# 640 tokens projected first, the other blocks between the gate/up steps; weights cast straight into one ring

**Profiler page.** How to read it: one execution, slowest core, us unless ns; L and a number is a source line. 1 busy time by engine, 2 the same in 40 slices (tenths; PEclk the granted TensorE clock), 3 DMA queues, 4 the chain that set the end, 5 groups by cost and what they waited for, 6 DMA issues and landing times.

```text
span 1641.4 us, 26953 instructions; the slowest of 8 cores (1619.9 to 1641.4 us)
## 1 busy us (share of the span) xinstructions
PE 1432.8 (87%) x7394; PEld 602.8 (37%) x7394; DVE 930.3 (57%) x1578; ACT 776.6 (47%) x2442; POOL 763.1 (46%) x1324
## 2 busy tenths in 40 slices
PE   2878352309999999999999999999999999999998
PEld 1334121103444443444444434444433444444443
DVE  1755242215777776566666665666666566666521
ACT  2222101005767665555656555655655555555520
POOL 1644342214555676544444665444456654444531
PEclk9898676758999999999999999999999999999999
DMA  9679989993447497644345886433377934333543
GB/s 214 146 142 171 193 147 134 113 135 94 104 124 179 116 255 191 184 98 124 101 91 145 242 211 150 120 91 102 92 209 187 246 98 116 91 91 71 157 140 122
DMA packets 254725, 235.39 MB, mean 143 GB/s; under 512 B 182769, under 2 KB 208754, under 8 KB 254066
## 3 DMA queue, kind: packets, MB, share of 16 engines
q1 hardware_dynamic: 248960, 206.10, 50.5%
q0 software_dynamic: 4672, 25.99, 12.1%
q10 hardware_dynamic: 946, 1.58, 0.4%
HBM read 190.85 MB, written 44.56 MB: 143 GB/s over the span
## 4 chain that ended last, share of the span: by engine, by line
PE 77%; DMA 11%; SPq 7%; issue 2%; DVE 1%; POOL 1%; ACT 1%; ACTq 0%; POOLq 0%; DVEq 0%
PE ps L638 41%; PE ps L655 20%; PE ps L669 7%; PE ps L606 5%; DMA scr_q<-eo 4%; SPq L350 4%; PE ps L562 3%; DMA bo_sb<-bout 2%; PE ps L623 2%; DMA xrow<-x_ffn 2%; SPq L394 2%; DMA tab_sb<-tab 2%; SPq L355 1%; DMA xn_fm<-xr 1%; DMA dT<-d_sb 0%
## 5 line engine op out<-in xcount | busy, mean ns | idle before, releaser
L638 PE MATMUL ps<-xn_fm,wgu 128*128 128x512 bf16 x3072 | 699.2, 380 | 33.0 <-DMA xn_fm<-xr 33.0
L873 ACT ACTIVATE p_sb<-ps,negm 128x256 bf16<-128x256 f32 x1024 | 475.7, 478 | 420.2 <-DVE negm L734 387.1
L501 POOL TENSOR_SCALAR p_sb<-p_sb,rz 128x256 bf16<-128x256 bf16 x512 | 247.6, 484 | 537.3 <-DVE rz L739 537.3
L638 PEld LDWEIGHTS ps<-xn_fm,wgu 128*128 128x128 bf16 x3072 | 285.1, 98 | 400.1 <-issue 84.1
L734 DVE TENSOR_REDUCE negm<-ps 128x4 f32<-128x1024 f32 x256 | 312.5, 1221 | 206.4 <-PE ps L606 206.1
L655 PE MATMUL ps<-h_sb,wd_sb 128*128 128x512 bf16 x1536 | 351.9, 380 | 0.0
L503 POOL TENSOR_SCALAR p_sb<-p_sb,rz,lamt 128x256 bf16<-128x256 bf16 x512 | 293.4, 573 | 0.0
L562 PE MATMUL ps<-xna,w_pair 128*128 128x512 bf16 (+1 forms) x720 | 157.2, 384 | 117.4 <-DVE r L725 115.4
L861 ACT ACTIVATE th<-ps,zbias 128x512 f32<-128x512 f32 x256 | 176.5, 689 | 129.7 <-PE ps L655 69.3
L873 ACT ACTIVATION_READ_ACCUMULATOR p_sb<-ps,negm 128x1 f32 x1024 | 214.0, 209 | 0.0
L655 PEld LDWEIGHTS ps<-h_sb,wd_sb 128*128 128x128 bf16 x1536 | 143.7, 98 | 181.9 <-issue 19.5
(11 more groups left out here) (50 smaller groups left out, 586.6 us busy)
## 6 DMA issues: line engine op xcount, KB each, us to landing
wgu<-scr_gu SPq DMA_DIRECT2D x96, 512.0 KB, 3.8
wd_sb<-scr_wd SPq DMA_DIRECT2D x43, 768.0 KB, 6.0
xrow<-x_ffn SPq DMA_DIRECT2D x32, 512.0 KB, 5.5
xt<-x_res SPq DMA_DIRECT2D x64, 256.0 KB, 3.8
out<-xt SPq DMA_DIRECT2D x64, 256.0 KB, 3.2
scr_gu<-wgu_i POOLq DMA_DIRECT2D x24, 512.0 KB, 9.8
xrow<-x_attn SPq DMA_DIRECT2D x17, 512.0 KB, 13.5
scr_q<-eo SPq DMA_DIRECT2D x128, 64.0 KB, 7.1
```

Source lines behind the costliest of these rows:

```text
L501: e.tensor_scalar(p_sb[r][:, h, 0, :], p_sb[r][:, h, 0, :], rz[:, r, 2 * h:2 * h + 1], CY, ALU.mult, ALU.mult)
L638: ins = e.matmul(ring_bank(RB[b][0]), wgu[i % 3][:, 8 * up + k, :], xn_fm[:, k, 512 * half:512 * half + 512], start=(k == 0), stop=(k == 7))
L873: ins = e.activation(p_sb[u % 4][:, h, p, :], score_ps(u)[:, h, p, :], AF.Exp, bias=negm[:, u % 4, i:i + 1], scale=1.0, accum_out=zs[:, u ...
```

**Old kernel.**

| | before |
|---|---|
| time, median of 3 runs | 1638.06 us (1635.45 to 1638.22) |
| span of the profiled execution | 1641.4 us (slowest of 8 cores, 1619.9 to 1641.4) |
| PE busy | 1432.8 us (87%) |
| DVE, ACT, POOL busy | 930.3, 776.6, 763.1 us |
| DMA | 235.39 MB, mean 143 GB/s |
| PE's longest waits | projections for VectorE 115.4 us in 10 waits; transposes for ScalarE 35.6 us in 6; first gate/up step for its rows 33.0 us |
| TensorE clock, 300 to 350 us | 0.56 of full speed |

**Computes.**

```python
def reference(x, Wq1, Wq2, Wk1, Wk2, Wv, Wout, bout, lq1, lk1, lq2, lk2, w_gate, w_up, w_down):
    # x (2, 16384, 1024) float32; E=1024, H=16 heads, G=2 key heads, W=256, D=64; int32 FFN weights
    xn = _layernorm(x)
    q1, q2 = rope(xn @ Wq1), rope(xn @ Wq2)            # 16 heads of 64
    k1, k2, v = rope(xn @ Wk1), rope(xn @ Wk2), xn @ Wv   # 2 heads of 64
    lam = clip(exp(lq1 @ lk1) - exp(lq2 @ lk2) + 0.8, 0.1, 0.9)
    # windows of 256 tokens at a stride of 128; softmax in each window
    a = softmax(q1w @ k1w.T / 8) @ vw - lam * softmax(q2w @ k2w.T / 8) @ vw
    a = a.reshape(windows * 256, E)[:16384]
    s = a @ Wout + bout
    gate, up = xn @ (w_gate / 127).T, xn @ (w_up / 127).T        # 3072 wide
    g = _silu((_silu(gate) * up) @ (w_down / 127).T)
    return x + s * g
```

**Modification.** 640 tokens (a block of 512 and one of 128) are projected ahead of group 0. The blocks 1 to 3 of 512 tokens are projected between gate/up steps 4 to 20 of groups 0 to 2, and their rows are turned by DMA transposes and not by TensorE. Rotation multiplies each of the two halves with cosine and sine in one instruction and adds with one instruction. A ring of four `wgu` tiles takes 123 tiles in order of use: in groups 0 and 1 GpSimd's queue casts int32 weights straight into the tile, and group 1 stores each tile to DRAM; groups 2 and 3 load these copies. The weights of the projections inside the groups are cast again into the same ring, 9 tiles a group. The first 64 attention units are spread over group 0's gate/up beats. Buffers move: the late projection's tiles lie over the tiles of the down part.

```diff
+JORD = [8, 0, 4, 1, 5, 2, 6, 3, 7]
+def _beats():
+    out, gs, ds = [], [], []
+    for j in JORD:
+        out += [("P", 0, j, 0), ("P", 0, j, 1), ("S", 0, j, 0)]
+    out += [("V", 0, 0, 0), ("W", 0, 0, 0)]
+    for g in range(4):
+        gs.append(len(out))
+        for m in range(24):
+            for h in range(2):
+                out += [("G", g, m, h), ("U", g, m, h)]
+            if g < 3 and m % 2 == 0 and 4 <= m <= 20:
+                j = JORD[(m - 4) // 2]
+                out += [("P", g + 1, j, 0), ("P", g + 1, j, 1)]
+            if g < 3 and m == 5:
+                out.append(("V", g + 1, 0, 0))
+        ds.append(len(out))
...
 def ub(u):
-    return (15 * u) // 8 if u < 64 else 121 + (5 * (u - 64)) // 2
+    if u < 64:
+        return GS[0] + 5 + 2 * u
+    if u < 192:
+        return GS[0] + 134 + (11 * (u - 64)) // 4
+    return GS[0] + 486 + (5 * (u - 192)) // 2
...
+for _t in range(NT):
+    if _t >= 4:
+        (CAST_AT if WT[_t][2] else FETCH_AT).setdefault(WT[_t - 4][7] + (2 if WT[_t][2] else 1), []).append(_t)
+    if WT[_t][4]:
+        KEEP_AT.setdefault(WT[_t][6] + 1, []).append(_t)
+CONV_AT = {GS[0] + 6 + 12 * m: m for m in range(8)}
...
-        wgu = [sb(f"wgu{i}", [128, 16, 128], BF16) for i in range(3)]
+        wgu = [sb(f"wgu{i}", [128, 16, 128], BF16) for i in range(4)]
...
-                    for a in range(4):
-                        src = eo[i % 3][32 * a:32 * a + 32, :, 0:tn]
-                        if j < 8:
...
+                    if j < 8:
+                        e.dma_start(out=scr_q[j, :, :, tb:tb + tn], in_=eo[i % 3][:, :, 0:tn]).then_inc(s_eo[i % 3], 16)
...
+                def fetch_weights(t):
+                    key, x, _, _, _, _, _, _ = WT[t]
+                    kept = WT[WT_OF["gu", 1, key[2]]]
+                    e.wait_ge(s_ws[kept[1]], 16 * kept[5])
+                    e.wait_ge(s_ff, FFN_OF(WT[t - 4][7]) + 1)
+                    if WT[t - 4][4]:
+                        e.wait_ge(s_ws[x], 16 * WT[t - 4][5])
+                    e.dma_start(out=wgu[x][:], in_=scr_gu[key[2]]).then_inc(s_wl[x], 16)
+                def keep_weights(t):
+                    key, x, _, n, _, _, _, _ = WT[t]
+                    e.wait_ge(s_wc[x], 16 * n)
+                    e.dma_start(out=scr_gu[key[2]], in_=wgu[x][:]).then_inc(s_ws[x], 16)
...
+                def cast_weights(t):
+                    key, x, _, _, _, _, _, _ = WT[t]
+                    if t >= 4:
+                        e.wait_ge(s_ff, FFN_OF(WT[t - 4][7]) + 1)
+                        if WT[t - 4][4]:
+                            e.wait_ge(s_ws[x], 16 * WT[t - 4][5])
+                    src = wgu_i[key[2]] if key[0] == "gu" else wqk[key[2]]
+                    e.dma_start(out=wgu[x][:].rearrange("p (x a) b -> p x (a b)", x=4),
+                                in_=src.rearrange("p (x k) -> p x k", x=4),
+                                max_dma_last_dim=2048).then_inc(s_wc[x], 16)
...
-                    e.tensor_tensor(eo[i % 3][:, 0, 0:tn], r12[i % 2][:, 0, 0:tn], r12[i % 2][:, 1, 0:tn],
-                                    ALU.subtract)
-                    e.tensor_tensor(eo[i % 3][:, 1, 0:tn], r34[i % 2][:, 0, 0:tn], r34[i % 2][:, 1, 0:tn],
+                    e.tensor_tensor(eo[i % 3][:, :, 0:tn], r_e[i % 2][:, :, 0:tn], r_o[i % 2][:, :, 0:tn],
                                     ALU.add).then_inc(s_rq, 1)
...
+                def project(b):
+                    _, blk_, j, o = BEATS[b]
+                    take_bank(RB[b][0])
+                    if blk_ == 0:
+                        w, src = w_pair[j], xna0
+                        if o == 0:
+                            e.wait_ge(s_wp[j], 16)
+                            e.wait_ge(s_ax, 5)
+                    else:
+                        _, x, _, n, _, _, _, _ = WT[WT_OF["p", blk_, j]]
+                        w, src = wgu[x][:].rearrange("p (k o) c -> p k o c", o=2), xna
...
+                    for k in range(8):
+                        ins = e.matmul(ring_bank(RB[b][0]), w[:, k, o, :], src[:, k, 0:512],
+                                       start=(k == 0), stop=(k == 7))
...
+                def rope(b):
+                    _, blk_, j, o = BEATS[b]
+                    i = ROT_OF[b + 1 - o]
+                    e.wait_ge(s_ff, FFN_OF(b) + 1)
...
+                    src = ring_bank(RB[b][0]).unsqueeze(1).to_broadcast([128, 2, 512])
+                    turn((r_o if o else r_e)[i % 2][:], src, tab_sb[:, 1 - o:3 - o, :], j).then_inc(s_dr, 1)
```

More of the change, by code:

```diff
@@ L37 @@
[L37 to L61, removed]
@@ L64 @@
[L64 to L87, removed]
@@ L90 @@
[L90 to L101, removed]
+NR = 49
+TB = lambda blk: 0 if blk == 0 else 640 + 512 * (blk - 1)
+CH0 = lambda blk: 0 if blk == 0 else 5 + 4 * (blk - 1)
+JORD = [8, 0, 4, 1, 5, 2, 6, 3, 7]
@@ new lines, in _beats @@
+def _beats():
[14 more added lines that the diff above has]
+        ds.append(len(out))
+        for h in range(2):
+            for i in range(8):
+                m = i if h == 0 else 7 - i
+                out += [("D0", g, m, h), ("D1", g, m, h), ("D2", g, m, h), ("O", g, m, h)]
+    return out, gs, ds
@@ L102 @@
+BEATS, GS, DS = _beats()
 NB = len(BEATS)
+POS = {bt: b for b, bt in enumerate(BEATS)}
 NU = 256
@@ L126, in _tenants @@
             ring.append(("a", q + 1))
-        if b < NB and BEATS[b][0] in ("G", "U", "D0", "O"):
+        if b < NB and BEATS[b][0] in TENANTS:
             by_beat[b] = (len(ring), ffn)
@@ L142, with _rot_span, _store_counts @@
 O_OF = {b: i for i, b in enumerate(O_B)}
-GB = lambda i: 160 * (i // 24) + 4 * (i % 24)
-FFN_OF = lambda b: RB[b][1]
+ROT_B = [b for b in range(NB) if BEATS[b][0] == "S" or (BEATS[b][0] == "P" and BEATS[b][3] == 1)]
+ROT_OF = {b: i for i, b in enumerate(ROT_B)}
+NROT = len(ROT_B)
+ROTS_THROUGH = [18, 27, 36, 45]
+def _rot_span(i):
+    kind, blk, j, _ = BEATS[ROT_B[i]]
+    return (j, 512, 128) if kind == "S" else (j, TB(blk), 512)
+def _store_counts():
+    tot, out = [0, 0, 0], []
+    for i in range(NROT):
+        tot[i % 3] += 16 * (8 if _rot_span(i)[0] == 8 else 1)
+        out.append(list(tot))
+    return out
@@ new lines, with _rows @@
+EO_TOT = _store_counts()
+K_ROTS = {BEATS[b][1] if BEATS[b][0] == "P" else -1: ROT_OF[b] for b in ROT_B if BEATS[b][2] == 8}
+def _rows():
+    seq, at = [], []
+    for i in range(5):
+        seq.append(("A", i))
+        at.append(None)
+    for i in range(8):
+        seq.append(("F", i))
+        at.append(None)
+    for g in range(4):
+        if g < 3:
+            for i in range(4):
+                seq.append(("A", 5 + 4 * g + i))
+                at.append(GS[g] + (-2 if g == 0 else -8) + 4 * i)
+        if g < 3:
+            for i in range(8):
+                seq.append(("F", 8 * (g + 1) + i))
+                at.append(DS[g] - 6 + 7 * i)
+    return seq, at
@@ new lines, with _row_slots @@
+ROWS, ROW_AT = _rows()
+SEQ_OF = {r: s for s, r in enumerate(ROWS)}
+LOAD_AT, STAT_AT, NORM_AT, TR_AT = {}, {}, {}, {}
+for _s in range(5, NR):
+    _r = 3 * (_s - 5) - 1 if _s < 13 else ROW_AT[_s]
+    LOAD_AT[max(_r, 0)] = _s
+    STAT_AT[_r + 3] = _s
+    NORM_AT[_r + 4] = _s
+    TR_AT[_r + 6] = _s
+def _row_slots():
+    held, slots, nth, prev = {}, [], [], []
+    for s in range(NR):
+        x = s % 6 if s < 13 else s % 2
+        slots.append(x)
+        prev.append(held[x][0] if x in held else None)
+        held[x] = (s, held[x][1] + 1 if x in held else 1)
+        nth.append(held[x][1])
+    return slots, nth, prev
@@ new lines, with _weight_tiles @@
+XS, XN, XPREV = _row_slots()
+XT_N = []
+for _s in range(NR):
+    XT_N.append(sum(1 for k in range(5, _s + 1) if k % 2 == _s % 2))
+XT_UP = lambda s, par: 16 * sum(1 for k in range(5, s + 1) if k % 2 == par)
+def _weight_tiles():
+    found = {}
+    for b, bt in enumerate(BEATS):
+        if bt[0] in ("G", "U"):
+            key = ("gu", bt[1], bt[2])
+        elif bt[0] == "P" and bt[1] >= 1:
+            key = ("p", bt[1], bt[2])
+        else:
+            continue
+        first, _ = found.get(key, (b, b))
+        found[key] = (first, b)
+    tiles = sorted(found, key=lambda k: found[k][0])
+    casts, loads, stores = [0] * 4, [0] * 4, [0] * 4
+    rows = []
+    for t, key in enumerate(tiles):
+        x = t % 4
+        cast = key[0] == "p" or key[1] < 2
+        if cast:
+            casts[x] += 1
+        else:
+            loads[x] += 1
+        keep = key[0] == "gu" and key[1] == 1
+        if keep:
+            stores[x] += 1
+        rows.append((key, x, cast, (casts if cast else loads)[x], keep, stores[x], found[key][0], found[key][1]))
+    return rows
@@ L147, in _down_loads @@
+WT = _weight_tiles()
+WT_OF = {r[0]: t for t, r in enumerate(WT)}
+NT = len(WT)
+CAST_AT, FETCH_AT, KEEP_AT = {}, {}, {}
+for _t in range(NT):
[4 more added lines that the diff above has]
+CONV_AT = {GS[0] + 6 + 12 * m: m for m in range(8)}
 def _down_loads():
@@ L151, in _down_loads @@
         m = BEATS[b][2]
```

(166 more changed lines are left out.)

459 lines of the change are left out of this document (197 added, 262 removed).

**Outcome.** Change in run time: -6.1%.

The changed kernel takes 1537.29 us (median of 4 runs, 1534.47 to 1542.70) against 1637.52 us before: ratio 0.939, 95% interval 0.936 to 0.942.

A forecast was written before the change was run, and what follows sets the result against it. TensorE was taken to bound the kernel from the first gate/up step on: 112 us front, 100 projection and 1269 rest make 1481; plus 35 (group 0) and 10 (group 1), 1526. Predicted 1525 us, 8 in 10 between 1470 and 1600.

The forecast's parts named there:

- the reading of what made the front long: Before the first gate/up step at 372.4 us: a stage waiting for rows, tables, stores and transposes; 640 of 2176 tokens stay.
- The front's length, 112 us foretold: Ahead of the first gate/up step: only transfer is left, some 24 MB at 215 GB/s, 112 us.
- The projection inside the groups, 33 us a group: Groups 0 to 2: 27 block-head steps cost 93 us of PE, about 100 with three value steps; 33 us in group 0.
- Group 0's gate/up part, 235 us by PE and 35 added: Group 0: PE needs about 235 us (317 less 114 plus 33), the DMA engines about 280 with casts; 35 us added.
- 280 us of work: DMA engines in group 0's gate/up part: casts by the old casts' 199 us, plus an estimated 80 for stores, rows, transposes.
- Group 1, 10 us added: Group 1: 33 casts and 24 copies out bring it near the DMA engines' limit; 10 us added.
- The strongest way to the other side: Group 0: DMA engines move 67 MB at 149 GB/s, 450 us for 235, total about 1700; slower by over 0.2%: 0.07.

**Why the prediction was right in its number and partly wrong in its cause.**

**The main cause.** The kernel is faster above all because the conversions of the feed-forward weights left the first stage, where they filled the DMA engines, and were replaced by casts straight into the weight tiles. With this part alone on the kernel before, all tokens still projected first, the ratio was 0.957 (0.950 to 0.964), about 70 of the 100 us: the first gate/up step came at 232 us in place of 372, and group 0's gate/up part paid 69 us back. With the conversions simply left out the front took 239 us, and the wait of the projections for VectorE fell from 115.4 to 23.9 us with the rotation unchanged: its buffers came free late because the stores landed late. With the tokens moved alone, and conversions from DRAM to DRAM kept, the ratio was 0.988. So the casts are the larger part in either order: 4.3% when they come first and 5% when they come on top of the moved tokens, where the tokens with all that goes with them bring 1.9 and 1.2%. Put on top of the casts, moving the tokens takes the profiled span from 1570.0 to 1535.4 us: the front falls from 232 to 99 us (133 us), the gate/up parts of groups 0 to 2 grow by 26, 32 and 35 us, and the rest by 5.

**The step that failed: the reading of what made the front long.** The prediction took the gain from the tokens left to later, named rows, tables, stores and transposes as what the front waited for, and counted the casts only on the other side, as a cost. The runs show that the conversions were what made these transfers late. The profile before carried the sign of it: the DMA engines' share was 0.94 over the 372 us of the front. The run without conversions fell to 0.74 there.

**The front's length, 112 us foretold, 99.1 measured.** The forecast divided 24 MB of transfers by 215 GB/s. The term was mis-sized by its bytes: it counted int32 and float32 weights at four bytes, and divided by a rate that counts bf16 bytes at the destination (with 30 conversions left out the profile's DMA bytes fell by the 17.6 MB that these write, and the HBM reads by 35.1 MB). In the profile after, 201 GB/s over 99.1 us are 19.9 MB.

**The projection inside the groups, 33 us a group.** Right: group 1's gate/up part grew by 32 us and group 2's by 35.

**Group 0's gate/up part, 235 us by PE and 35 added.** The 235 are a few us too many, since the down part from which they were worked out takes 127 to 129 us with its attention and not 114; the sum itself carries the old 196.3 us, 33 of projection and the 35, so 265. The part took 291.5 us, 27 more. That the DMA engines would set it was right: 280 us of work were foretold for them, of which 80 us, for stores, rows and transposes, were worked out from no row, and share times length is 1.07 x 291.6, 312 us. By the forecast's own figures 45 us were missing and not the 35 added. What PE would wait for was not said; no weight tile was late. The waits were the transposes of the attention (29.0 us in five), the first load of queries (14.2 us), and a lower clock after them. Leaving out seven of the eight down conversions took the transposes' wait to 2.7 us and the stage to 266 us. Of the remaining 37 us over the old part with its projection PE idled 30, 15.6 of them for the first query load and the rest in waits of at most 5 us.

**Group 1, 10 us added.** The forecast expected its casts and stores to bring it near the DMA engines' limit. They did, at a share of 1.06, but no wait came of it: 220.5 us is 188.5 and the projection. The down parts of groups 0 to 2 took 4 to 7 us more each, which had no term; PE waited there for ScalarE and VectorE 6.9, 9.6 and 6.5 us, and 1.1 us each in those of groups 0 and 1 before. Group 3 took 10 us less. The errors of -13 (front), +27, -11 and +2 (gate/up parts of groups 0 to 2), +15 (down parts) and -10 us (group 3) nearly cancel. That 1526 us met 1537 so closely is luck.

**The strongest way to the other side.** The forecast's case for a slower kernel was that the DMA engines move 67 MB in group 0's gate/up part at 149 GB/s, 450 us. The rate came true, 147 GB/s. The 67 MB did not: 147 GB/s over 291.6 us are 43 MB. The casts write 25.7 MB of it; counted at their source, at twice that, they would account for the difference.

The Trainium skill, page "DMA: Bandwidth & Descriptors", section "Issuing engines are not separate DMA queues", says that DMAs started by SyncE, ScalarE or GpSimd run on the same 16 engines and interleave. The traces agree: with casts and conversions on GpSimd's queue SyncE's transposes of the attention took 8.4 us from issue to landing by the median in group 0's gate/up part (25.9 at most), against 3.1 us (6.1) before, and 6.5 us (14.9) with seven conversions fewer.

**What to carry to other kernels.**

Before work is reordered around a long first stage, run that stage once with its background transfers left out: here it showed 133 of 372 us in one run. A wait that names one engine can have its cause further back: PE waited for VectorE, that for GpSimd, that for a store, and the store for the DMA engines. A conversion that only has to be done before its first use is better kept away from transfers that the front waits for; cast straight into the tile that needs it, it was worth 4.3% here. When the DMA engines are full, look for the waits at the short, late transfers (transposes, small loads), not at the big ones with several tiles of lead, and count bytes on the side that the profile's rate counts.

**What the runs showed of the hardware that was not expected.**

SyncE issued a DMA transpose in 1.2 us by the median, but one in group 0 of the changed kernel took 14.3 us to issue, and SyncE issued nothing else meanwhile. The others in that part took 6.4 us at most, and with seven down conversions fewer the longest was 6.5 us. The longest was 6.0 us in the kernel before, 15.5 us with the casts alone and 38.0 us with the tokens moved alone.

Full DMA engines did not always mean a wait. At a share of 1.07 with 147 GB/s, in group 0, PE waited 29.0 us for the transposes; at 1.06 with 188 GB/s, in group 1, not at all, though they took 6.4 us to landing there by the median (11.2 at most). Group 0 has the conversions from DRAM to DRAM, group 1 stores of finished tiles; its attention units also stand further apart (2.75 beats against 2), and no run changed that alone. Share times length falls from 312 to 250 us when seven of these conversions go, an estimate of 9 us of all 16 engines for each, for 0.786 MB written.
